# Four fused graph layers: buffers re-divided, the low term of a split matmul issued apart, and a new order of work

**Profile.** The page is one execution under the profiler, slowest core; times in us unless marked ns, Lnnn a source line. Parts: engine busy times, 40 slices in busy tenths (PEclk is TensorE's granted clock), DMA queues, the critical chain, the costliest instruction groups (busy, mean ns, idle before and its releaser), DMA issues.

```text
span 2320.9 us, 45286 instructions
## 1 busy us (share of the span) xinstructions
PE 1999.9 (86%) x14964; PEld 1806.0 (78%) x14980; DVE 1872.8 (81%) x5746; ACT 1432.2 (62%) x3691; POOL 1137.6 (49%) x1229
## 2 busy tenths in 40 slices
PE   1899899988999889988899989998899988999756
PEld 0899788878888778887788878887888878888643
DVE  6866988878888787888878888888888889788764
ACT  1555575745768466675657657574676847576353
POOL 2556554455455554555454555545544555444400
PEclk9999999999999899999999989999999999999865
DMA  4201010110001101010101101011000111001011
GB/s 128 73 1 38 6 42 19 50 37 23 24 19 54 32 32 33 24 38 29 43 19 33 51 7 42 19 49 37 23 24 19 54 33 45 19 29 33 23 37 37
DMA packets 75901, 79.98 MB, mean 34 GB/s; under 512 B 10850, under 2 KB 66180, under 8 KB 75652
## 3 DMA queue, kind: packets, MB, share of 16 engines
q1 hardware_dynamic: 65472, 73.68, 9.8%
q10 hardware_dynamic: 10180, 3.20, 0.6%
HBM read 68.21 MB, written 8.65 MB: 33 GB/s over the span
## 4 chain that ended last, share of the span: by engine, by line
PE 41%; DVE 32%; ACT 10%; issue 9%; POOL 4%; DMA 2%; ACTq 1%; DVEq 0%; POOLq 0%
PE ps L1474 9%; PE ps L1447 9%; DVE u L1114 6%; PE ps L1300 5%; DVE st L947 4%; PE ps L1366 4%; PE ps L1428 3%; DVE z L959 3%; PE ps L1387 2%; PE ps L1465 2%; PE ps L1315 2%; ACT u L898 2%; POOL rstd L691 2%; DVE u L1051 2%; PE ps L1429 2%
## 5 line engine op out<-in xcount | busy, mean ns | idle before, releaser
L738 POOL TENSOR_TENSOR gl<-gf,gh 128x512 fp32r<-128x512 f32 x384 | 544.3, 1417 | 402.8 <-DVE gh L1290 402.7
L926 ACT ACTIVATE gf<-ps,b1T 128x256 f32<-128x256 f32 x768 | 320.0, 475 | 222.9 <-PE ps L1447 217.4
L1447 PE MATMUL ps<-hTh,W1h 128*128 128x256 f32 x1536 | 321.9, 291 | 11.7 <-issue 11.7
L1447 PE MATMUL ps<-hTh,W1l 128*128 128x256 f32 x1536 | 311.1, 284 | 0.0
L1447 PE MATMUL ps<-hTl,W1h 128*128 128x256 f32 x1536 | 310.9, 284 | 0.0
L1474 PE MATMUL ps<-W2h,gh 128*128 128x258 f32 x1536 | 276.6, 302 | 11.6 <-DVE gh L1290 10.7
L689 POOL TENSOR_TENSOR ve<-mv,epsG 128x2 f32<-128x2 f32 (+1 forms) x269 | 90.2, 335 | 388.8 <-DVE mv L953 387.8
L1290 DVE CAST gh<-gf 128x512 fp32r<-128x512 f32 x384 | 193.2, 503 | 100.6 <-ACT gf L926 99.7
L1474 PE MATMUL ps<-W2h,gl 128*128 128x258 f32 x1536 | 252.8, 287 | 17.4 <-POOL gl L738 16.3
L1447 PEld LDWEIGHTS ps<-hTh,W1h 128*128 128x128 f32 x1536 | 238.9, 191 | 13.0 <-issue 12.9
L1474 PE MATMUL ps<-W2l,gh 128*128 128x258 f32 x1536 | 248.8, 284 | 0.0
(11 more groups left out here) (229 smaller groups left out, 4458.2 us busy)
## 6 DMA issues: line engine op xcount, KB each, us to landing
u<-target_rows SPq DMA_DIRECT2D x60, 512.0 KB, 3.9
xc<-in_x_dram SPq DMA_DIRECT2D x64, 128.0 KB, 3.3
xt<-in_x_dram SPq DMA_DIRECT2D x16, 512.0 KB, 4.5
out_dram<-V SPq DMA_DIRECT2D x15, 512.0 KB, 3.2
u<-in_L_gnn_W_dram SPq DMA_DIRECT2D x12, 512.0 KB, 3.8
adjM<-in_adj_dram SPq DMA_DIRECT2D x32, 128.0 KB, 2.2
adjT<-in_adj_dram SPq DMA_DIRECT2D x15, 256.0 KB, 4.1
xc<-target_rows SPq DMA_DIRECT2D x4, 512.0 KB, 3.7
```

The costliest lines, as they stand in the source:

```text
L738: pool.tensor_tensor(gl[:, (FP * o + p) % NS, :], gf[:, (FP * o + p) % NG, :], gh[:, (FP * o + p) % NS, :].bitcast(F32), ALU.subtract).the ...
L926: i = act.activation(gf[:, (FP * o + p) % NG, c * CM:(c + 1) * CM], ps[:, FF1 + p % 2, c * CM:(c + 1) * CM], ACT.Gelu, bias=b1T[:, l, 2 * ...
L1447: ins = pe.matmul(ps[:, FF1 + p % 2, c % 2 * CM:(c % 2 + 1) * CM], w[:, l, k, c * P:(c + 1) * P], v[s][:, k, :], start=(i == 0 and k == 0) ...
```

**Timings so far.**

| what | value |
|---|---|
| time, median of 3 runs | 2319.27 us (2317.61 to 2319.91) |
| the profiled execution, its own time | 2322.88 us |
| its span in the trace | 2320.9 us |
| granted TensorE clock, mean | 0.953 |
| TensorE matmuls busy | 1999.9 us, 86% |
| VectorE busy | 1872.8 us, 81% |
| ScalarE busy | 1432.2 us, 62% |
| GpSimd busy | 1137.6 us, 49% |

**Reference program.**

```python
def L0(x, mask):                              # three layers l
        si, sj = x @ attn_w[l, :d], x @ attn_w[l, d:]
        attn = softmax(where(mask, leaky_relu(si[:, :, None] + sj[:, None, :] + attn_b[l]), -inf))
        h = layernorm(x + einsum('bij,bjd->bid', attn, x), g1[l], beta1[l])
        ff = gelu(h @ W1[l] + b1[l], approximate=False) @ W2[l] + b2[l]     # 256 -> 1024 -> 256
        x = layernorm(h + ff, g2[l], beta2[l])
...
x = x + L0(relu(layernorm(x)), adj)
x = x + L1(relu(layernorm(x)), adj)           # attention, one head, ELU
x = x + L2(relu(layernorm(x)), adj)           # attention, eight heads
x = x + L3(relu(layernorm(x)), adj)           # dense, and counts of 16 labels times a table
```

**Change tried.** The split layer inputs hTh and hTl lie in two buffers instead of four, with a wait for FF1 of the segment two earlier. gf has three buffers instead of two, gh and gl four instead of three. The third term of FF2 (W2h by gl) becomes a function of its own with its own places. All tables of places have new numbers; those of the feed-forward part, the layer's second normalisation and the tail's third stage are shown.

```diff
-FF1_AT = (9, 56, 77, 257)
-GELU_AT = (31, 114, 178, 388)
-GH_AT = (38, 181, 271, 364)
-GL_AT = (108, 215, 322, 343)
-FF2_AT = (217, 240, 424, 453)
+FF1_AT = (11, 92, 132, 292)
+GELU_AT = (11, 128, 272, 337)
+GH_AT = (61, 201, 306, 361)
+GL_AT = (57, 153, 242, 396)
+FF2_AT = (239, 294, 437, 439)
+FF2_LOW_AT = (338, 346, 478, 484)
...
-M_N2, M_N2_RS, M_XN, M_XB, M_X1 = 115, 138, 119, 148, 193
+M_N2, M_N2_RS, M_XN, M_XB, M_X1 = 88, 75, 94, 174, 91
...
-N_Z = (225, 842, 2258)
-N_ZT = (284, 903, 2253)
-N_ZT_COPY = (322, 935, 2336)
+N_Z = (243, 830, 2265)
+N_ZT = (297, 913, 2316)
+N_ZT_COPY = (280, 931, 2290)
...
-G2_BACK, G2_X3 = 2058, 2169
+G2_BACK, G2_X3 = 2183, 2174
...
-        hTh = [sb(f"hTh{s}", [P, KC, CM], F32R) for s in range(NSTR)]
-        hTl = [sb(f"hTl{s}", [P, KC, CM], F32R) for s in range(NSTR)]
+        hTh = [sb(f"hTh{s}", [P, KC, CM], F32R) for s in range(2)]
+        hTl = [sb(f"hTl{s}", [P, KC, CM], F32R) for s in range(2)]
...
-        NG, NS = 2, 3
+        NG, NS = 3, 4
...
+                    if exists(c.it, c.o - 2):
+                        dve.wait_ge(*ff1_filled(Seg(c.it, SL, c.o - 2), FP))
                     dve.wait_ge(*hT_ready(c.n, KC))
-                    dve.tensor_copy(hTh[c.s][:, :, :], hT[c.s][:, :, :]).then_inc(hTh_ready.sem, 1)
+                    dve.tensor_copy(hTh[c.s % 2][:, :, :], hT[c.s][:, :, :]).then_inc(hTh_ready.sem, 1)
...
-                for i, (w, v) in enumerate(((W2h, gh), (W2l, gh), (W2h, gl))):
-                    if i != 1:
-                        pe.wait_ge(*(gh_ready if i == 0 else gl_ready)(n, p + 1))
+                pe.wait_ge(*gh_ready(n, p + 1))
+                for w in (W2h, W2l):
                     for c in (2 * p, 2 * p + 1):
                         for g in range(GM):
                             m = c % 2 * CM + g * P
-                            ins = pe.matmul(y[g], v[:, r, m:m + P], w[:, l, c, :], start=False,
-                                            stop=(c == FC - 1 and i == 2), skip_group_check=True)
+                            pe.matmul(y[g], gh[:, r, m:m + P], w[:, l, c, :], start=False, stop=False,
+                                      skip_group_check=True)
+
+            def ff2_low(it, o, p):
+                n, l, r = Seg(it, SL, o), o // NSTR % L, (FP * o + p) % NS
+                pe.wait_ge(*gl_ready(n, p + 1))
+                for c in (2 * p, 2 * p + 1):
+                    for g in range(GM):
+                        m = c % 2 * CM + g * P
+                        ins = pe.matmul(ps[:, FF2 + g, 0:DX], gl[:, r, m:m + P], W2h[:, l, c, :],
+                                        start=False, stop=(c == FC - 1), skip_group_check=True)
                 ins.then_inc(g_used.sem, 1)
```

More of the change, by code:

```diff
@@ L58 @@
-N_AT = (195, 789, 2202)
-N_RS = (287, 771, 2223)
-N_Z = (225, 842, 2258)
-N_ZT = (284, 903, 2253)
-N_ZT_COPY = (322, 935, 2336)
[L63 to L78, removed]
-G2_BACK, G2_X3 = 2058, 2169
-G3_CNT, G3_CNT_COPY, G3_RES = 2220, 2270, 2265
-G3_OUT = (2283, 2329, 2354, 2358)
-G3_SUM = (2309, 2367)
+FF1_AT = (11, 92, 132, 292)
[3 more added lines that the diff above has]
+FF2_AT = (239, 294, 437, 439)
@@ new lines @@
+FF2_LOW_AT = (338, 346, 478, 484)
+M_N2, M_N2_RS, M_XN, M_XB, M_X1 = 88, 75, 94, 174, 91
+M_LN0, M_LN0_RS, M_Z0, M_MASK = 5, 55, 54, 157
+M_SCORES, M_T, M_MAX, M_EXP = 409, 362, 410, 493
+M_ET, M_ET_COPY, M_RECIP = 620, 648, 544
+M_AGG, M_HP, M_N1_RS, M_HN = 671, 715, 765, 834
+M_HT, M_HT_COPY, M_HTH, M_HTL = 1027, 1080, 1110, 1057
+COUNT_AT = (30, 35, 255, 279)
+TREE_AT = (230, 344)
+N_AT = (229, 785, 2208)
+N_RS = (182, 817, 2189)
+N_Z = (243, 830, 2265)
+N_ZT = (297, 913, 2316)
+N_ZT_COPY = (280, 931, 2290)
@@ new lines @@
+G1_V = (363, 395, 401, 407)
+G1_V_COPY = (343, 356, 391, 403)
+G1_SCORES, G1_T, G1_MAX, G1_EXP = 423, 445, 418, 445
+G1_ET, G1_ET_COPY, G1_RECIP, G1_AGG, G1_ELU_EXP, G1_ELU = 517, 511, 545, 635, 709, 724
+G2_V = (948, 966, 986, 992)
+G2_V_COPY = (936, 959, 999, 1013)
+G2_BT, G2_BT_COPY = 1005, 1034
+G2_SUM = (1144, 1393, 1534, 1706)
+G2_LEAKY = (1194, 1499, 1588, 1844)
+G2_MAX = (1225, 1505, 1625, 1863)
+G2_EXP = (1298, 1531, 1715, 1949)
+G2_ET = (1428, 1612, 1870, 2058)
+G2_ET_COPY = (1463, 1659, 1902, 2069)
@@ L84 @@
+G2_AGG = (1516, 1670, 1997, 2100)
+G2_AGG_COPY = (1535, 1709, 1985, 2093)
+G2_BACK, G2_X3 = 2183, 2174
+G3_CNT, G3_CNT_COPY, G3_RES = 2246, 2260, 2327
+G3_OUT = (2354, 2366, 2368, 2398)
+G3_SUM = (2367, 2386)
 PIECES_AT = (60, 260)
@@ L714, in main @@
                     pool.wait_ge(*hTh_ready(c.n, 1))
-                    pool.tensor_tensor(hTl[c.s][:, :, :], hT[c.s][:, :, :], hTh[c.s][:, :, :].bitcast(F32),
+                    pool.tensor_tensor(hTl[c.s % 2][:, :, :], hT[c.s][:, :, :], hTh[c.s % 2][:, :, :].bitcast(F32),
                                        ALU.subtract).then_inc(hTl_ready.sem, 1)
@@ L1447, in ff1 @@
                             ins = pe.matmul(ps[:, FF1 + p % 2, c % 2 * CM:(c % 2 + 1) * CM],
-                                            w[:, l, k, c * P:(c + 1) * P], v[s][:, k, :],
+                                            w[:, l, k, c * P:(c + 1) * P], v[s % 2][:, k, :],
                                             start=(i == 0 and k == 0), stop=(i == 2 and k == KC - 1))
@@ L1454, in ff2 @@
                 y = [ps[:, FF2 + g, 0:DX] for g in range(GM)]
-                ins = None
                 if p == 0:
@@ L1482, in ff @@
                     ff2(it, o, FF2_AT.index(h))
+                if h in FF2_LOW_AT:
+                    ff2_low(it, o, FF2_LOW_AT.index(h))
             def init(h, o):
```

**After the run.** Change in run time: -3.2%.

The kernel takes 2244.04 us (median of 4 runs, 2240.27 to 2247.68) where the kernel before, timed with it, takes 2318.44 us (2315.81 to 2319.91). The ratio is 0.968, 95% interval 0.9657 to 0.9703: 74 us less. The profiled execution has a span of 2246.0 us beside 2320.9 us.

A forecast was written before the change was run, and what follows sets the result against it. TensorE was taken to bound the steady part, with about 205 us idle to win. Waits removed, 16 + 5 + 20 + 5 = 46 us, less 14 us of new waits, gave net 32 us: 2287 us, range 2235 to 2330.

The forecast's parts named there:

- sum of 46 us of waits taken away, less 14 us of new ones: TensorE's waits: 16 for gl, 5 for gh, 20 for the tail input, 5 for qT, less 14 new; net 32 us.
- idle time was called all that a new order can win: TensorE in the steady part, 130 to 2180 us: about 205 us of idle time is all there is to win.
- The 16 us of waiting for gl: TensorE's 16.3 us wait for gl should go nearly whole, the low term standing behind the next pair's high terms.
- The 5 us for gh: TensorE's 10.7 us wait for gh: perhaps half goes with a third activation buffer and a fourth pair of splits.
- The 20 us at the normalised tail input: Transposes' wait for the normalised tail input, 83.7 us, the largest: a quarter of it, 20 us, should go.
- The 5 us for the waits for qT: The transposes' waits for qT, 29.7 us, should lose some 5 us by later places.
- The 14 us set against the gain for the late last low term: New waits of 14 us: the last low term, at 484, stands right before the layer's second normalisation at 88 of the next slot.
- The danger: Late low term holds VectorE at the second normalisation, some 0.4 us in each of 96 segments; chance of slower 0.27.
- The time of 2345 us given for this danger: About 2345 us if the late low term holds VectorE, the order trades waits for others and no gain is kept.
- The deeper buffers and the halved ones: Third activation buffer and fourth split pair: perhaps half of 10.7 us for gh; two layer-input splits: no new wait that bites.
- GpSimd's low part: Stays as slow, 1417 ns each; its wait for gh is idle time of an engine with half its time free.

**Why the prediction had the direction right and the size wrong.**

The change was forecast to save 32 us (2287 us, with 2235 to 2330 as the range); it saved 74 us, more than twice that, though the time lies within the range.

**The main cause.** The gain is that of the new order of issue, not of the buffers: the new buffers in the old order took 2316.6 us, the new order with the old number of activation and split buffers 2244.5 us. In the steady part TensorE was idle for 46 us less and busy for 29 us less. Most of what the new order is worth hangs on one place in it: the low terms of the first two pairs stand between the tail's transposes and the matmuls that use ScalarE's copies of the transposes. With those two low terms moved behind these matmuls the kernel took 2322.36 us, as long as before the change; with all low terms joined to their pairs it took 2294.17 us, and with only the first two at that place 2246.95 us. So within the new order the place is worth 47 to 78 us. By the traces about a quarter of the larger loss are the two waits for the copies in each tail (21.8 us in the whole run), and most of the rest is TensorE's clock. After a wait of 3.7 us for the normalised tail input the granted clock is down. With these low terms moved away it stayed at 0.50 or 0.51 through the third stage's matmuls in seven of fourteen tails, and the matmuls took 11.2 to 11.5 us there; with the low terms in place they took 6.1 to 7.3 us in all fourteen.

Against the kernel before, only a part of this is a gain. There the third stage had matmuls of FF1 at that place, and its projections took 6.1 to 6.9 us; the new order takes that FF1 away and sets low terms in its stead. The first stage had nothing there: its projection waited 11.7 us for the copies and was busy for 76.4 us, and after the change it does not wait and is busy for 59.8 us. That is 28 us of the 74, against 17 us more of waiting for the tail input in front of the transposes. The rest of the gain lies in other places of the order.

**The step that failed** is the sum of 46 us of waits taken away, less 14 us of new ones. It held TensorE's busy time fixed (idle time was called all that a new order can win), and it counted the low term only as slack in front of TensorE's wait for gl. Term by term:
- Busy time was put at nothing, since no matmul was taken out. It fell by 29 us. By the granted clock about 10 us of that are the clock. The other 19 us were not told apart; they belong to the new order, since 17 us of them show in it with the low terms joined as well.
- The 16 us of waiting for gl did go from the list (16.3 to 3.3 us), but are worth nothing: with the last two low terms joined again the wait was back at 15.8 us and the time 2246.95 us.
- The 5 us for gh were right in size (10.7 to 6.2 us) and wrong in their reason, the deeper buffers: with the new buffers in the old order the wait was 10.1 us, with the new order and the old number of buffers 6.5 us.
- The 20 us at the normalised tail input were the wrong way round: that wait grew from 83.7 to 100.4 us. The low terms that no longer stand ahead of the transposes leave them waiting longer; with the low terms joined it is 78.3 us. Read by itself, this line would have told of a slower kernel.
- The 5 us for the waits for qT, the copies, were far too little. The transposes' wait for them fell from 29.7 to 8.8 us, and the first projection's, 11.7 us, which the sum did not have, went altogether.
- The 14 us set against the gain for the late last low term did not come: VectorE's wait for it at the second normalisation is 7.9 us, and it is 8.0 us with the low term joined. The danger is real all the same. In the old order, with each low term set behind the next pair, that wait was 97.3 us and the kernel took 2387.26 us. The time of 2345 us given for this danger does not come out of its own terms: 0.4 us in 96 segments are 38 us, which makes about 2358 us.

That idle time fell by 46 us, the very sum of the waits named, is luck: the largest wait named went the other way, and waits for the copies that were put at little or nothing made up for it.

**What held.** The deeper buffers and the halved ones were said to bring little of their own. With the old order and all new buffers the time did not move (ratio 0.9997). GpSimd's low part stayed as slow (1417 and 1446 ns), and its wait for gh, 402.8 us before and 759.9 us after, did no harm.

**What stays open.** With the low terms joined the new order is still 22 us faster than the kernel before. Its steady part has 48 us less idle time of TensorE, 34 us more of the low clock, and 17 us less busy time that no run explains. How the 74 us divide over the places of the new order, beyond the 28 us at the first projection, is not shown. Nor was it shown why the clock returns sooner in one case than in the other.

**What to carry to other kernels.**

In this kernel, work that waits for nothing was worth most between two operations of the busiest engine that depend on each other through another engine. Look for pairs such as a transpose, its copy elsewhere, and the matmul on the copy, and set independent matmuls between them; and when an order is rewritten, see what stood there before. Judge such a place by the whole steady part, idle time and granted clock together: here the list of waits grew at its top while the kernel became 3% faster. Deeper buffers are only worth their memory if an order uses them; this one did as well without.

**What the runs showed of the hardware.**

TensorE can stay at 1.2 GHz while it is busy. With the first two low terms moved behind the tail's matmuls it was busy, by the profile, for 14.66 of 15 us between 755 and 770 us, and the granted clock was 0.50 throughout; with the low terms ahead of them the same tail matmuls ran at 1.00 in the spot shown. The Trainium skill, "TensorE: Matmul & The Clock Gate", section "What's actually happening", says that the clock is set by how busy the array has been of late. The trace agrees in the fall, behind a wait of 3.7 us; in those 15 us the engine was busy and the level stayed low.

VectorE's operations got shorter by the order alone: it is busy for 1766.2 us instead of 1872.8, with the same 5746 instructions (1873.3 us with the new buffers in the old order, 1766.0 us with the new order and the old number of buffers). Two groups before:

```profile
L1114 DVE SCALAR_TENSOR_TENSOR u<-u,srcT,neg 128x128 f32<-128x128 f32 x480 | 174.6, 436 | 10.4 <-DMA u<-target_rows 10.2
L959 DVE TENSOR_SCALAR wh<-wh,mv,rstd 128x256 f32<-128x256 f32 x192 | 127.7, 706 | 0.0
```

And the same two after:

```profile
L1117 DVE SCALAR_TENSOR_TENSOR u<-u,srcT,neg 128x128 f32<-128x128 f32 x480 | 136.0, 355 | 10.3 <-DMA u<-target_rows 10.3
...
L960 DVE TENSOR_SCALAR wh<-wh,mv,rstd 128x256 f32<-128x256 f32 x192 | 74.3, 429 | 2.7 <-POOL rstd L692 2.5
```

In the kernel before, two normalisations that take 0.40 us each elsewhere took 1.70 us together while GpSimd made a low part. VectorE's timeline:

```profile
454.08 1.70 DVE L959 TENSOR_SCALAR wh<-wh,mv,rstd 128x256 f32<-128x256 f32 x2
```

and GpSimd's:

```profile
454.23 1.39 POOL L738 TENSOR_TENSOR gl<-gf,gh 128x512 fp32r<-128x512 f32 x1 [0.36 <-DVE gh L1290]
```

The Trainium skill, "SBUF — State Buffer", section "SBUF: two separate sides", says that VectorE (in some of its operations) and GpSimd share a pair of ports which one of them holds for a whole instruction while the other is blocked. The trace agrees: the longer of the two normalisations took 1.38 us, about the 1.39 us of the low part. It is not what made this kernel faster by itself: with the first two low terms moved, at 2322.36 us, these two groups took 355 and 428 ns, as short as after the change.
